# Reordering TensorE's shared ups, gates and first routed tiles around the routing of a graph + mixture-of-experts layer

**Profiler page.** How to read it: one execution, slowest core, us unless ns; L and a number is a source line. 1 busy time by engine, 2 the same in 40 slices (tenths; PEclk the granted TensorE clock), 3 DMA queues, 4 the chain that set the end, 5 groups by cost and what they waited for, 6 DMA issues and landing times.

```text
span 336.0 us, 5853 instructions
## 1 busy us (share of the span) xinstructions
PE 321.1 (96%) x1925; PEld 274.7 (82%) x1925; DVE 226.6 (67%) x436; ACT 164.8 (49%) x269; POOL 76.6 (23%) x94
## 2 busy tenths in 40 slices
PE   6999999998999999989998999999999999999994
PEld 2889897787798897869997888887888888878873
DVE  3999999976746638754557658556665565591884
ACT  2996999991131323533057575544655455610000
POOL 6750270001011010200121432222134310004840
PEclk9999999999999999999999999999999999999999
DMA  7960022000010156395051494797979982215894
GB/s 253 348 176 2 2 97 76 1 2 17 0 62 3 62 188 216 102 345 208 3 188 64 150 343 153 275 359 288 298 276 351 359 340 81 111 62 178 313 347 155
DMA packets 26752, 57.58 MB, mean 171 GB/s; under 512 B 2701, under 2 KB 16281, under 8 KB 26724
## 3 DMA queue, kind: packets, MB, share of 16 engines
q1 hardware_dynamic: 20198, 33.89, 29.6%
q0 software_dynamic: 3888, 14.16, 12.5%
q10 hardware_dynamic: 2638, 9.17, 6.9%
HBM read 66.25 MB, written 14.03 MB: 239 GB/s over the span
## 4 chain that ended last, share of the span: by engine, by line
PE 69%; ACT 16%; DVE 5%; DMA 4%; issue 3%; SPq 1%; DVEq 0%; POOL 0%; ACTq 0%
PE ps L1402 35%; PE ps L1680 17%; PE ps L1526 6%; ACT sw_raw L797 5%; PE ps L1670 4%; DMA y_acc<-in_x 4%; ACT arena_r L732 2%; ACT sw_raw L805 2%; PE ps L1561 1%; PE ps L1412 1%; PE ps L1688 1%; PE ps L1489 1%; ACT arena_r L847 1%; ACT xt L713 1%; ACT raw L769 1%
## 5 line engine op out<-in xcount | busy, mean ns | idle before, releaser
L1402 PE MATMUL ps<-arena_r 128*128 128x512 f32 (+1 forms) x264 | 67.3, 401 | 0.2 <-DVE arena_r L1132 0.2
L1680 PE MATMUL ps<-big,tile 128*128 x272 | 61.8, 380 | 1.5 <-ACT tile L908 1.0
L1402 PE MATMUL ps<-xt,arena_r 128*128 128x314 f32 (+2 forms) x312 | 59.7, 343 | 0.2 <-DVE xt L1123 0.2
L1402 PE MATMUL ps<-arena_r,xt 128*128 128x286 f32 (+1 forms) x360 | 59.0, 305 | 0.4 <-DVE arena_r L517 0.4
L1680 PEld LDWEIGHTS ps<-big,tile 128*128 128x128 f32 x272 | 51.4, 190 | 9.6 <-issue 2.2
L1402 PEld LDWEIGHTS ps<-arena_r 128*128 128x128 f32 (+1 forms) x264 | 48.0, 188 | 11.0 <-DVE arena_r L1132 0.6
L1402 PEld LDWEIGHTS ps<-xt,arena_r 128*128 128x128 f32 (+1 forms) x312 | 50.2, 187 | 6.4 <-DVE xt L1123 0.4
L637 POOL DMA_INDIRECT big<-xrow,tok_i x17 | 31.5, 1855 | 100.1 <-PE ps L1670 75.8
L1402 PEld LDWEIGHTS ps<-arena_r,xt 128*128 128x128 f32 (+1 forms) x360 | 49.2, 187 | 1.4 <-DVE arena_r L517 0.6
L938 ACT ACTIVATE arena_r<-raw 128x2048 fp32r x17 | 32.5, 1910 | 26.8 <-DMA raw<-in_L_ffn_W 16.9
L1331 DVE TENSOR_TENSOR arena_r<-raw,arena_r 128x2048 fp32r<-128x2048 f32 x17 | 38.8, 2282 | 2.1 <-ACT arena_r L938 2.1
(11 more groups left out here) (224 smaller groups left out, 383.3 us busy)
## 6 DMA issues: line engine op xcount, KB each, us to landing
big<-in_L_ffn_W SPq DMA_DIRECT2D x19, 1024.0 KB, 7.5
raw<-in_L_ffn_W SPq DMA_DIRECT2D x19, 1024.0 KB, 10.9
yrow<-work ACTq DMA_DIRECT2D x17, 512.0 KB
raw<-in_L_gnn_W_rel SPq DMA_DIRECT2D x2, 1144.0 KB, 10.6
y_acc<-in_x SPq DMA_DIRECT2D x4, 512.0 KB, 7.9
xrow<-work SPq DMA_DIRECT2D x4, 512.0 KB, 2.9
raw<-in_L_ffn_sW SPq DMA_DIRECT2D x2, 1024.0 KB, 5.9
sw_raw<-in_L_ffn_sW SPq DMA_DIRECT2D x2, 1024.0 KB
```

Of the source, the lines that this page charges most:

```text
L1402: ins = pe.matmul(out_ap, a, b, start=start and k == 0, stop=stop and k == n - 1)
L1680: ins = pe.matmul(ps[1][:, i % 2, 0:HID], xg_t[:, k * P:(k + 1) * P], big[:, bass.ds(ring * UNIT + k * HID, HID)], start=k == 0, stop=k == ...
```

**Old kernel.**

| | before |
|---|---|
| time, median of 3 | 337.83 us |
| the profiled execution's own time, its span | 337.76 us, 336.0 us |
| TensorE busy | 321.1 us (96%) |
| VectorE busy | 226.6 us (67%) |
| ScalarE busy | 164.8 us (49%) |
| GpSimd busy | 76.6 us (23%) |
| granted TensorE clock, mean | 1.0 |
| share of TensorE in the chain that ended last | 69% |

**Task.**

```python
x = x + gnn(layernorm(x), edges)                 # 20000 edges, 2 relations
xf = layernorm(x)                                # [625, 1024]
sh = gelu(einsum('td,sdh->sth', xf, sW1) + sb1)  # 2 shared experts, 256 hidden
shared = (einsum('sth,shd->std', sh, sW2) + sb2).mean(axis=0)
gates = xf @ rW + rb                             # [625, 8]
topk_vals, topk_idx = top_k(gates, 2)
p = softmax(topk_vals)
w = sum(p[:, :, None] * onehot(topk_idx), axis=1)
h = gelu(einsum('td,edh->eth', xf, W1) + b1)     # 8 routed experts
y = einsum('eth,ehd->etd', h, W2) + b2
out = x + shared + einsum('te,etd->td', w, y)
```

**Modification.** The gates of the two token halves go to two other PSUM banks, each with a copy of its own. Five of eight steps of the first half's gates stand ahead of the last tile's row transposes; parts of the second shared expert's first up (and a first half of its rest on VectorE) stand ahead of the second half's gates. The remaining ups are cut at other steps around the transposed gates, the mask matmuls and the token matmuls. The copy of `tok_i` stands among VectorE's table steps. The last half up stands between `tile_rows(1)` and `tile_hidden(0)`, and the order of ScalarE and VectorE there follows. ScalarE splits the second shared weight ahead of the fourth tile's row scaling.

```diff
--- before.py
+++ after.py
@@ -250,7 +250,9 @@
         at_lo = sb("at_lo", [P, 2, T], I32)
         hot_lo = tile[:, D + 2 * HID:D + 2 * HID + T * P].bitcast(F16).rearrange("p (c n) -> p c n", c=2 * T)
         hot_hi = tile[:, D + 2 * HID + T * P:D + 2 * HID + T * (P + NT)].bitcast(F16).rearrange("p (c n) -> p c n", c=2 * T)
-        is_past = sb("is_past", [NE, NT, NE])
+        past_at = h_in_at + 2 * HID
+        assert past_at + NT * NE <= (KF + 1) * D
+        is_past = tile[0:NE, past_at:past_at + NT * NE].rearrange("p (i e) -> p i e", e=NE)
         til_e = sb("til_e", [NE, NT])
         til_hot = sb("til_hot", [NE, NT])
         e_row = sb("e_row", [NE, 1])
@@ -341,6 +343,7 @@
         s_root = sem("s_root")
         s_x3d = [sem(f"s_xrow{i}") for i in range(2)]
         s_g = sem("s_g")
+        s_half = sem("s_halflo")
         s_gd = sem("s_gd")
         s_ge = sem("s_ge")
         s_mask = sem("s_mask")
@@ -688,6 +691,10 @@
         def yt_bank(t):
             return ps[2 + t % 2][:, 1, 0:(KF + 1) * P].rearrange("p (k n) -> p k n", n=P)
+        def gate_bank(a):
+
+            return ps[2 + a][0:2 * NE, 1, 0:NL]
+
         def hidden_bank(q):
             return ps[(3, 2, 0, 3)[q]]
@@ -868,8 +875,8 @@
                     act.activation(yt_tail[0:TAIL, 0:rows[t]], yt_bank(t)[0:TAIL, KF, 0:rows[t]],
                                    ACT.Copy).then_inc(s_yhi, 1)
                 if s == T:
+                    split_hi(1, False)
                     rows_out(s - 2)
-                    split_hi(1, False)
                 t = s - 2
                 if 0 <= t < T:
                     split_rows(t, T + t)
@@ -881,9 +888,9 @@
                     act.wait_ge(s_m, s + 1)
                     act.activation(e_sb[0:r, :], m_sb[0:r, :], ACT.Exp).then_inc(s_e, 1)
-            act.wait_ge(s_gt, 1)
-            act.activation(g_t.rearrange("p (a n) -> p a n", a=2), ps[0][0:2 * NE, :, 0:NL],
-                           ACT.Copy).then_inc(s_gts, 1)
+            for a in range(2):
+                act.wait_ge(s_gt, a + 1)
+                act.activation(g_t[:, a * NL:(a + 1) * NL], gate_bank(a), ACT.Copy).then_inc(s_gts, 1)
             act.wait_ge(s_gd, 1)
             act.activation(ge[:, :], gd[:, :], ACT.Exp).then_inc(s_ge, 1)
@@ -945,14 +952,14 @@
             hidden(2)
             act.wait_ge(s_lo, NLO)
             rows_t_out(0)
-            hidden(3)
+            hidden_hi(2)
             act.wait_ge(s_tab, 1)
             rings = [ring_of(0), ring_of(1)]
             w2_hi(0, rings[0])
-            hidden_hi(2)
+            rows_t_out(1)
+            hidden(3)
+            tile_gelu(0)
             hidden_hi(3)
-            rows_t_out(1)
-            tile_gelu(0)
             w2_hi(1, rings[1])
             for i in range(NT):
                 ring_next = ring_of(i + 2) if i + 2 < NT else None
@@ -1205,8 +1212,15 @@
                     stats(t, T + t, s_x2, t + 1)
                 elif t == T - 1:
                     add_last_output()
-                    split_rows_lo(T - 2, 2 * T - 2)
-                    split_lo(1, False)
+                    dve.wait_ge(s_hi, U_SW1 + 1 + 3 - NLN)
+                    raw_v, hi_v, lo_v = unit_views(1, False)
+                    for first in (0, KD // 2):
+                        ks = slice(first, first + KD // 2)
+                        ins = dve.tensor_tensor(lo_v[:, ks], raw_v[:, ks], hi_v[:, ks].bitcast(F32), ALU.subtract)
+                        if first == 0:
+                            ins.then_inc(s_half, 1)
+                            split_rows_lo(T - 2, 2 * T - 2)
+                    ins.then_inc(s_lo, 1)
             dve.wait_ge(s_g, 1)
             whole = T - 1
@@ -1264,6 +1278,8 @@
                                    iota_t[0:NE, :].rearrange("p (i a) -> p i a", a=1).to_broadcast([NE, NT, NE]),
                                    ALU.is_le))
             step(dve.tensor_reduce(til_e[:, :], is_past[:, :, :], AX.X, ALU.add))
+            dve.wait_ge(s_tok, 1)
+            dve.tensor_copy(tok_i[:, :], ps[1][:, 1, 64:64 + NT]).then_inc(s_idx, 1)
             step(dve.tensor_scalar(til_e[:, :], til_e[:, :], float(NE - 1), None, ALU.min))
             dve.tensor_scalar(til_hot[:, :], til_e[:, :], e_row[:, :], None, ALU.is_equal).then_inc(s_eh, 1)
             v.mark(dve.tensor_copy(tab[:, 0, :], til_e[0:1, :]))
@@ -1278,8 +1294,6 @@
             step(dve.scalar_tensor_tensor(til_kept[:, :], til_run[:, :], 1.0, til_kept[:, :], ALU.is_gt, ALU.max))
             dve.tensor_tensor(tab[:, 1, :], til_new[:, :], til_kept[:, :], ALU.mult).then_inc(s_tab, 1)
-            dve.wait_ge(s_tok, 1)
-            dve.tensor_copy(tok_i[:, :], ps[1][:, 1, 64:64 + NT]).then_inc(s_idx, 1)
             dve.wait_ge(s_bt, 2)
             dve.tensor_copy(b1_tile[:, :, :], ps[1][:, 1, 96:96 + KH * NT].rearrange("p (m n) -> p m n", m=KH)) \
                 .then_inc(s_bg, 1)
@@ -1317,8 +1331,7 @@
             step(dve.tensor_copy(w_hi[:, :, :], w_sb[:, :, 0:NX]))
             dve.tensor_tensor(w_sb[:, :, B_GAP:B_GAP + NX], w_sb[:, :, 0:NX], w_hi[:, :, :].bitcast(F32),
                               ALU.subtract).then_inc(s_w, 1)
-            for q in range(2, 4):
-                hidden_scale(q)
+            hidden_scale(2)
             def tile_lo(i):
@@ -1347,11 +1360,12 @@
                     dve.wait_ge(r_h, i - 1)
                 dve.tensor_copy(h_in[i % 2], ps[1][:, i % 2, 0:HID]).then_inc(r_c, 1)
+            hidden_lo(2)
             keep_u(0)
-            for q in range(2, 4):
-                hidden_lo(q)
             w2_lo(0, rings[0])
+            hidden_scale(3)
             tile_lo(0)
+            hidden_lo(3)
             ring_next = rings[1]
             for i in range(NT):
                 ring, ring_next = ring_next, ring_of(i + 2) if i + 2 < NT else None
@@ -1554,14 +1568,15 @@
                         ins.then_inc(s_oh, 1)
                 ins.then_inc(s_o, 1)
-            def gates(a):
-
-                for k in range(KD):
+            def gates(a, first, last):
+
+                for k in range(first, last):
                     for n in range(2):
-                        ins = pe.matmul(ps[0][0:2 * NE, a, 0:NL], rw_hl[:, k, :, :].rearrange("p a e -> p (a e)"),
+                        ins = pe.matmul(gate_bank(a), rw_hl[:, k, :, :].rearrange("p a e -> p (a e)"),
                                         xt[:, n, k, a * NL:(a + 1) * NL],
                                         start=(k == 0 and n == 0), stop=(k == KD - 1 and n == 1))
-                return ins
+                if last == KD:
+                    ins.then_inc(s_gt, 1)
             def up_half(e, m, a, first=0, last=KD):
@@ -1620,19 +1635,25 @@
             up_half(0, 1, 0, 2, 4)
             rows_t(x3, s_x3, T - 2, 2 * T - 2)
             up_half(0, 1, 0, 4, KD)
+            pe.wait_ge(s_rw, 2)
+            gates(0, 0, 5)
             rows_t(x3, s_x3, T - 1, 2 * T - 1)
-            pe.wait_ge(s_rw, 2)
+            gates(0, 5, KD)
             pe.wait_ge(s_x2, T)
-            gates(0)
+            pe.wait_ge(s_half, 1)
+            up_half(1, 0, 0, 0, 3)
             pe.wait_ge(s_xlo, 2 * T)
-            gates(1).then_inc(s_gt, 1)
-            up_half(0, 0, 1).then_inc(f_h, 1)
-            pe.wait_ge(s_gts, 1)
+            gates(1, 0, KD)
+            up_half(1, 0, 0, 3, 4)
+            pe.wait_ge(s_lo, U_SW1 + 2)
+            up_half(1, 0, 0, 4, 6)
+            pe.wait_ge(s_gts, 2)
             for t in range(T):
                 ins = pe.transpose(ps[1][0:rows[t], 0, 2 * t * NE:2 * (t + 1) * NE],
                                    g_t[:, t * P:t * P + rows[t]], ident[0:2 * NE, 0:2 * NE])
             ins.then_inc(s_g, 1)
-            up_half(0, 1, 1).then_inc(f_h, 1)
+            up_half(1, 0, 0, 6, KD)
+            up_half(0, 0, 1, 0, 4)
             pe.wait_ge(s_mask, 1)
             for t in range(T + 1):
                 o = ps[1][:, 1, t * NE:(t + 1) * NE]
@@ -1641,9 +1662,8 @@
                     ins = pe.matmul(o, (before if s == t else ones_h)[0:rows[s], :], mask[0:rows[s], s, :],
                                     start=s == 0, stop=s == last)
             ins.then_inc(s_pos, 1)
-            pe.wait_ge(s_lo, U_SW1 + 2)
-            up_half(1, 0, 0)
-            up_half(1, 0, 1).then_inc(f_h, 1)
+            up_half(0, 0, 1, 4, KD).then_inc(f_h, 1)
+            up_half(0, 1, 1).then_inc(f_h, 1)
             pe.wait_ge(s_hl, 2)
             for c in range(2 * T):
@@ -1651,8 +1671,7 @@
                 ins = pe.matmul(ps[1][:, 1, 64:64 + NT], hot_lo[0:r, c, :], hot_hi[0:r, c, :],
                                 start=c == 0, stop=c == 2 * T - 1)
             ins.then_inc(s_tok, 1)
-            pe.wait_ge(f_g, 1)
-            up_half(1, 1, 0)
+            up_half(1, 0, 1).then_inc(f_h, 1)
             pe.wait_ge(s_eh, 1)
             pe.wait_ge(s_idx, 1)
             pe.wait_ge(s_b1, 16)
@@ -1660,6 +1679,8 @@
```

(10 more changed lines are left out.)

**Predicted.** TensorE was taken to bound the kernel where the change acts, so only its idle time could be won: 337.8 - 1.24 - 1.00 + 0.2 for new small gaps = 335.8 us, range 334.9 to 337.2.

**Effect.** New time over old: 0.9939, so faster.

The changed kernel takes 335.69 us, the median of six runs (335.20 to 336.44), against 337.89 us for the kernel before in the same comparison (337.35 to 338.29): a ratio of 0.9939, 95% interval 0.9923 to 0.9956. In a second comparison it took 336.20 us (eight runs) against 337.36 us (25 runs): 0.9963, interval 0.9945 to 0.9980. It is faster in both, by 2.2 and by 1.2 us; the two intervals overlap between 0.9945 and 0.9956, which is 1.5 to 1.9 us. The spans of the profiled executions differ by 1.5 us (336.0 and 334.5 us).

A forecast was written before the change was run, and what follows sets the result against it.

The forecast's parts named there:

- No matmul goes away, so only idle time can be won: From the graph layer's end to the first routed tiles TensorE is busy nearly throughout; only its two waits can be won.
- The first gap: Before the last row transposes TensorE waits 1.24 us for VectorE's rest of earlier rows; ten gate matmuls, about 1.5 us, cover it.
- The second gap: Before the second routed tile's up TensorE waits 1.00 us for ScalarE's copy of transposed rows; a 3.75 us half up covers it.
- The routing chain, placed earlier, has cover: Gate transposes to mask: VectorE needs about 2.7 us, 18 up matmuls take 2.8 us; at most some tenths are lost.
- The second shared weight lands in time for its earlier split on ScalarE: The 1.90 us split moves into 3.58 us idle ahead of row scaling, costing nothing if the weight lands by about 136.9.
- the slower case: Weight lands only near 139, beside the other load in flight: 338.8 us; slower overall was given 0.07.
- the two delays of 2 and 1.2 us: With a late weight, row scaling, row transposes and gates shift some 2 us; mask and tokens outrun cover by another 1.2.
- the 0.2 us of small gaps: Allowance in the sum for new small gaps: 0.2 us added.
- whether the gain reaches the end: The routed tiles follow at TensorE's pace, so the gain should reach the kernel's end.

**Why the prediction was right, and where it was off.**

**The main cause.** The kernel is faster because TensorE, busy for 96% of the span, stands idle 1.6 us less around the routing: its wait ahead of the last tile's row transposes fell from 1.24 to 0.45 us, and its wait of 1.00 us ahead of the second routed tile's up is gone, less 0.18 us of a new small gap. Both waits were opened again by order alone: the gates behind the transposes, the half up ahead of the first tile's up, and VectorE's rest of the rows ahead of its new half split. The new PSUM banks, the finer pieces and the earlier copy of the places were kept. That kernel waited 0.89 and 0.99 us at the two places and took 0.9991 (0.9979 to 1.0002) of the time before, against 0.9939 and 0.9963 for the whole change.

**No matmul goes away, so only idle time can be won.** Right: TensorE was busy 321.1 us before and 321.5 us after with the same 1925 matmuls.

**The first gap: ten gate matmuls, 1.5 us, ahead of the last tile's row transposes cover the 1.24 us wait.** This is the term that was mis-sized: 0.79 us was won. The gates took 1.59 us, but ScalarE's row scaling, which the transposes need, started 0.90 us later than before (143.53 and 142.63 us). The prediction named only what ended last, VectorE's rest of the rows before (144.05 us), and took everything else to stay where it was. The row scaling had ended only 0.20 us earlier (143.85 us), so it was next in line to hold up the transposes. The same change moved a VectorE subtraction of two SBUF tiles (1.22 us) into a place where VectorE had been idle, just as GpSimd began the row scaling, and GpSimd's one-column instruction took 1.23 us in place of 0.19. With VectorE's rest of the rows put ahead of that subtraction, and nothing else changed, the instruction took 0.19 us, the wait was gone, and the stretch from the fourth tile's transposes to the third routed tile's was 0.72 us shorter (ratio 0.9932 beside 0.9963). With all the gates behind the transposes the wait was 1.91 us in place of 0.45, so the gates do cover 1.46 us.

**The second gap: a half up of 3.75 us between the second tile's transposes and its up covers the 1.00 us wait.** Right, in mechanism and size. Transposes and the up that reads them had 0.38 us of TensorE's work between them, against a copy by ScalarE of 1.0 us; now they have 3.74 us more. The prediction gave as the reason that ScalarE now copies those rows before the last shared gelu. That order doesn't close the gap by itself: with it kept and only the half up put back ahead of the first tile's up, TensorE waited 0.99 us and the ratio rose from 0.9963 to 0.9985. It is a condition beside it, though this was read from the kernel and the trace and not run: the gelu waits for the half up and started at 178.09 us, and a copy behind it would come after TensorE wants the rows, at 178.11 us. Now the copy starts at 174.60 us.

**The routing chain, placed earlier, has cover.** Right, and as close as the prediction had it for the mask: VectorE ended it at 154.80 us, TensorE used it at 154.86, behind 18 matmuls of 2.87 us, and didn't wait. The prediction didn't speak of the gather of the first routed rows, which is as close. It started at 162.40 us and its rows were used at 167.46, 5.06 us later. With the copy of its places put back behind VectorE's tables, it started at 163.57 us and TensorE waited 0.54 us for it, until 168.33: 4.76 us. So the cover had some 0.3 us to spare, and the copy's new place is what keeps it. In the kernel before, the copy stood behind the tables at no cost, as the tables ended at 164.70 us and the token matmuls only at 165.22. The change takes 12 of the 48 up matmuls out between the mask matmuls and the token matmuls. Where the copy was put back, the token matmuls ended at 161.27 us and the copy behind the tables started at 162.40 us, 1.1 us later.

**The second shared weight lands in time for its earlier split on ScalarE.** Right: ScalarE began the split at 135.10 us without a wait, in idle time. The condition of the slower case, a landing near 139 us, didn't occur. (The 338.8 us of that case are 335.6 us and the two delays of 2 and 1.2 us, without the 0.2 us of small gaps.) The prediction had the move cost nothing. It earned something: with the two waits opened again and the split left in its new place, the first wait was 0.89 us in place of 1.24, as ScalarE's copy of the fourth tile's rows came 0.45 us sooner after their transposes.

**The sum, and whether the gain reaches the end.** Forecast was 337.8 - 1.24 - 1.00 + 0.2 = 335.8 us. By the traces the terms are 0.79, 1.00 and 0.18, or 1.61 us, where 1.51 us is found up to the third routed tile, and 1.48 us at the shared downs (301.27 us before, 299.79 us after): the gain did reach the end. The median of 335.69 us meets the forecast within 0.1 us, but in part by luck. The two comparisons give 2.2 and 1.2 us, and the traces 1.5 us between them: in the forecast's direction and three quarters of its 2.0 us. The rest of the agreement is the scatter of single runs, 335.2 to 336.4 us.

**What to carry to other kernels.**

When TensorE is nearly full, list its waits in the timeline. For each, find what it waits for, and put work that TensorE must do anyway ahead of the instruction that waits. What moves there must not have been the cover of something else (here of the gather, whose places had to be copied earlier). Look also at what ended just before the wait's end, as it sets the next wait (here the row scaling, 0.20 us before). And before another engine's instruction is moved into an idle slot, look at what the other engines do in that slot: here a VectorE subtraction moved beside a one-column GpSimd instruction on the way to the next wait gave back 0.45 us of a gap that had been paid for.

**What the runs showed of the hardware.**

VectorE's subtraction with both inputs in SBUF held up a GpSimd instruction that reads SBUF until it ended: 1.22 to 1.23 us in place of 0.19, in all five traces with that order and in none of the three others. GpSimd's next instruction, which ran beside a VectorE subtraction with one input in PSUM, kept its 0.55 us. The Trainium skill, page "SBUF — State Buffer", section "Who interferes with whom", says that a VectorE instruction with two SBUF inputs contends with a GpSimd instruction that reads SBUF, and that one with at most one SBUF input outside the 2-port modes doesn't. Both halves agree with these figures.

In the kernel with all the gates behind the last row transposes, a wait of 1.91 us there went with a lower clock in most runs: a mean granted clock of 0.993 to 0.995 in nine of twelve runs, at 338.0 to 339.2 us, where the kernels with waits of up to 1.24 us there stayed at 0.996 to 1.00. The shift of order alone explains 1.2 us of the 2.3 us that this kernel lost against the changed one. That the longer wait is what lowered the clock is argued, not shown. A mean just under 1.00 need not cost anything: in the trace of the changed kernel, with a mean of 0.998, the granted clock was 1.00 up to 333.0 us and 0.50, the lower of its two levels (1.2 GHz), from 333.5 us on, when TensorE had had no matmul since 330.28 us.
